# Early inputs in spare buffers, weight rounding mostly on GpSimd, y statistics by groups, and down sums kept in PSUM, in a fused cross-attention and feed-forward kernel

### Which function is being tuned?

```python
x = x + attention(layernorm(x), ctx, ctx)      # causal, scaled by 32 ** -0.5
y = layernorm(x)
gate, up = y @ w_gate.T, y @ w_up.T
out = x + (silu(gate) * up) @ w_down.T
```

### What was edited?

- The x and ctx of batch 1 are loaded at tick 21 into spare rooms, where before they were loaded into x_in and ctx_in once these were free.
- Five buffers take the weight pieces where six did; the loads are issued by SyncE, where ScalarE did it. GpSimd rounds three pieces of four, where it rounded every second one.
- The statistics of y are taken group by group (128 columns) as the attention output is added, where before they were taken by whole tiles in the tail; the tail's places of norm and transposes move, and y has a second buffer (odd tiles), so that it doesn't wait for the transpose of the tile just before.
- In SECOND the split queries and keys alternate between two buffers, and SyncE issues the fills that ScalarE did; its first group goes to the stacks without a copy.
- Where a step feeds two tiles (SECOND, LAST), the down products of all groups are summed in PSUM, and VectorE adds them to x once.
- Two unused matmuls a tick are put into three ticks of the overlap of FIRST and SECOND.

```diff
-Tail = namedtuple("Tail", "stats moments norm turned split")
-TAIL = Tail({(21, 0): (0,), (21, 1): (1,), (34, 1): (2,), (34, 2): (3,)}, {(22, 0): 0, (34, 2): 1},
-            {(30, 1): 0, (32, 1): 1, (35, 0): 2, (35, 2): 3}, {(31, 0): 0, (33, 0): 1, (35, 2): 2, (36, 1): 3},
+Tail = namedtuple("Tail", "moments norm turned split")
+TAIL = Tail({(22, 0): 0, (34, 1): 1},
+            {(30, 1): 0, (32, 1): 1, (35, 0): 2, (35, 1): 3}, {(31, 0): 0, (33, 0): 1, (36, 0): 2, (36, 1): 3},
             {(36, 2): 0, (37, 0): 1, (37, 1): 2, (37, 2): 3})
 TAIL_SECOND = TAIL._replace(split={(34, 1): 0, (35, 0): 1, (36, 0): 2, (36, 1): 3})
-TAIL_FIRST = Tail({(34, 1): (2, 3)}, {(34, 1): 1}, {(34, 2): 2, (35, 0): 3}, {(35, 0): 2, (35, 1): 3},
-                  {(35, 0): 2, (35, 2): 3})
+TAIL_FIRST = Tail({(34, 1): 1}, {(34, 2): 2, (35, 0): 3}, {(35, 0): 2, (35, 1): 3}, {(35, 0): 2, (35, 1): 3})
...
-W_BUFFERS = 6
+W_BUFFERS = 5
 GU_LO, DN_LO = 3, 2
 PIECES_READ = 33
+BATCH_1_READ = 21
...
-        first_y_ps = (None, None, *down_ps)
+        first_y_ps = (None, None, score_ps, turn_ps)
...
-            return isinstance(i, int) and i == 0 and g < FILLS
+            return i == 0 or (i, g) == (1, 0)
+        def split_buffer(i, g):
+            if i == 1 and g % 2 == 1:
+                return gu_lo[:, 2].rearrange("p u k n -> p (u k n)").rearrange("p (a n) -> p a n", a=4)
+            return split[:]
         def split_into(i, g):
-            return stacks[:, g % 2, 0:2].rearrange("p h q n -> p (h q) n") if direct(i, g) else split[:]
+            if direct(i, g):
+                return stacks[:, g % 2, 0:2].rearrange("p h q n -> p (h q) n")
+            return split_buffer(i, g)
...
+        def x_loaded(n):
+            return w_buffers[-1].rearrange("p (t d) -> p t d", t=2) if n == 1 else x_in
+        def ctx_of(n):
+            if n == 1:
+                room = p_parts[:].rearrange("p a b n -> p (a b n)").bitcast(F32)
+                return room[:, 0:2 * dim].rearrange("p (t d) -> p t d", t=2)
+            return ctx_in[:]
...
+        def adds(i, k, tile, step):
+            if len(step.fed) == 2:
+                before = 0 if i == 1 else 2 + groups * T_PAIR * (pairs - 1)
+                return before + tile - step.fed[0]
+            return 2 + groups * T_PAIR * (i - 2) + T_PAIR * k + tile
...
+        def y_buffer(step, tile):
+            if tile % 2 == 0:
+                return y_in[:]
+            return h_full[:, 1] if step is FIRST else v_rest[:].rearrange("p t h d -> p (t h d)")
...
+        def owner_of(n):
+            return 0 if n % 4 == 0 else 1
...
+            def load_batch_1():
+                sp.dma_start(x_loaded(1), row(x_batch, 1)).then_inc(x_in_loaded, 16)
+                sp.dma_start(ctx_of(1), row(ctx_batch, 1)).then_inc(ctx_loaded, 16)
+            def load_piece(n):
+                if n == pieces - 1:
+                    sp.wait_ge(in_normed, 4)
+                elif n >= W_BUFFERS:
+                    done, count = hi_rounded(n - W_BUFFERS)
+                    sp.wait_ge(done, count)
+                piece = order_read[n]
+                source = (gu_w[piece].rearrange("p u k n -> p (u k n)") if piece < h_tiles else
+                          dn_w[piece - h_tiles].rearrange("p h d -> p (h d)"))
+                sp.dma_start(w_buffers[w_buffer_of(n)], source).then_inc(w_loaded[w_buffer_of(n)], 16)
...
+                if n == 2:
+                    for buffer in stack_loaded[1]:
+                        sp.wait_ge(buffer, stack_count(1, FILLS - 1))
+                        sp.sem_inc(sp_passed, 1)
...
+                    if step is SECOND:
+                        fill_from(sp, i, filled_at(i, t - 2, step), 2)
...
+                for n in pieces_at(t - 1):
+                    if n + W_BUFFERS < pieces:
+                        load_piece(n + W_BUFFERS)
+                if t == BATCH_1_READ:
+                    load_batch_1()
...
+                            if a == 0 or len(step.fed) == T_PAIR:
+                                pe.wait_ge(down_free, 2 + adds(i, a, b, step) - behind + 1)
...
+                                   start=(c == 0 and (a == 0 or len(step.fed) == T_PAIR)),
+                                   stop=(c == 3 * per - 1 and (a == groups - 1 or len(step.fed) == T_PAIR)))
...
+                if step is FIRST and H_PAIR <= t < H_PAIR + OVERLAP - 1:
+                    keep_busy()
+                    keep_busy()
...
-            def y_stats_of(i, tile):
-                if tile % 2 == 0:
-                    dve.wait_ge(x_att_added, fills(i, 2 * tile + 4))
-                dve.bn_stats(y_stats[:, tile % 2, :], attended(i)[:, tile, :]).then_inc(y_stats_done, 1)
+            def y_stats_of(i, g):
+                dve.wait_ge(x_att_added, fills(i, g) + 1)
+                for n in range(2):
+                    dve.bn_stats(y_stats[:, n, g % 4, :], attended(i)[:, 2 * (g // 4) + n, (g % 4) * P:(g % 4 + 1) * P]
+                                 ).then_inc(y_stats_done, 1)
...
-                if tile != step.y_tiles[0]:
-                    dve.wait_ge(y_turned, tokens(i, tile))
-                dve.tensor_scalar(y_in[:], attended(i)[:, tile, :], y_moments[:, tile, 0:1],
+                elif step is FIRST:
+                    for owner in range(2):
+                        dve.wait_ge(w_hi_done[owner], rounded_by(owner))
+                if tile >= 2 and tile - 2 in step.y_tiles:
+                    dve.wait_ge(y_turned, tokens(i, tile - 1))
+                if tile == 1:
+                    dve.wait_ge(v_ready, 2 * batch(i, 2) + 1 if step.batches == 2 else 2 * batch(i, 0) + 2)
+                dve.tensor_scalar(y_buffer(step, tile), attended(i)[:, tile, :], y_moments[:, tile, 0:1],
...
-                n = sums(i, k, tile, step)
-                dve.wait_ge(down_done, n + 1)
-                if k:
-                    dve.wait_ge(down_free, 2 + n - len(step.fed) + 1)
+                if k < groups - 1 and len(step.fed) == 2:
+                    return
+                dve.wait_ge(down_done, sums(i, k, tile, step) + 1)
+                if k and len(step.fed) == T_PAIR:
+                    dve.wait_ge(down_free, 2 + adds(i, k, tile, step) - T_PAIR + 1)
...
+                    before = g - 2 if i == 1 else g - 1
+                    if (i, before) != (1, -1) and not direct(i, before):
+                        for j in range(4):
+                            act.wait_ge(stack_loaded[before % 2][j], stack_count(i, before))
...
-                if part == 2 and filled_at(i, t - 1, step) is not None:
+                if part == 2 and filled_at(i, t - 1, step) is not None and step is not SECOND:
...
-                    for n in pieces_at(t - 1):
-                        if n + W_BUFFERS < pieces:
-                            load_piece(n + W_BUFFERS)
...
```

More of the change, by code:

```diff
@@ L375, in build, with rounded_by, hi_rounded @@
             b.rearrange("p t d -> p (t d)") for b in (dn_raw[:], attended(1)[:, 0:2], attended(1)[:, 2:4], h_full[:], attended(0)[:, 0:2])]
-        assert len(w_buffers) == W_BUFFERS
-        made_early = {18: 0, 19: h_tiles, W_BUFFERS * 4 - 1: 1}
+        assert len(w_buffers) == W_BUFFERS + 1 and pieces % W_BUFFERS == 4
+        made_early = {pieces - 4: 0, pieces - 3: h_tiles, pieces - 1: 1}
         others = [n for n in range(pieces) if n not in made_early.values()]
         order_read = [made_early[n] if n in made_early else others.pop(0) for n in range(pieces)]
+        def owner_of(n):
+            return 0 if n % 4 == 0 else 1
+        def rounded_by(owner, count=None):
+            return sum(owner_of(n) == owner for n in range(pieces if count is None else count))
+        def hi_rounded(n):
+            return w_hi_done[owner_of(n)], rounded_by(owner_of(n), n + 1)
         def pieces_at(t):
@@ L408, in flat, with w_buffer_of, w_load_count @@
             return weights.rearrange("p u k n -> p (u k n)")
+        def w_buffer_of(n):
+            return W_BUFFERS if n == pieces - 1 else n % W_BUFFERS
+        def w_load_count(n):
+            return 16 if n == pieces - 1 else 16 * (n // W_BUFFERS) + 16
         def hi_weights(n):
@@ L548, in attention @@
                     load_batch(i, 1)
-                if t == 24 and step.batches == 2:
+                if t == 24 and step.batches == 2 and step is not FIRST:
                     load_batch(i, 2)
@@ L589, in store @@
                 for tile in step.fed:
-                    sp.wait_ge(down_free, 2 + sums(i, groups - 1, tile, step) + 1)
+                    sp.wait_ge(down_free, 2 + adds(i, groups - 1, tile, step) + 1)
                     sp.sem_inc(sp_passed, 1)
@@ L599, in _ @@
             load_batch(0, 1)
-            load_x(0, FIRST)
+            for n in range(W_BUFFERS):
+                load_piece(n)
+                if n == 1:
+                    load_x(0, FIRST)
             for t in ticks_of(FIRST):
                 attention(0, t, FIRST)
+                for n in pieces_at(t - 1):
```

(66 more changed lines are left out.)

45 lines of the change are left out of this document (20 added, 25 removed).

### Where does the old version spend its time?

The page is one execution under the profiler, slowest core; times in us unless marked ns, Lnnn a source line. Parts: engine busy times, 40 slices in busy tenths (PEclk is TensorE's granted clock), DMA queues, the critical chain, the costliest instruction groups (busy, mean ns, idle before and its releaser), DMA issues.

```text
span 1365.8 us, 23420 instructions
## 1 busy us (share of the span) xinstructions
PE 1308.3 (96%) x7678; PEld 1064.9 (78%) x7678; DVE 897.5 (66%) x2482; ACT 583.6 (43%) x1229; POOL 415.2 (30%) x397
## 2 busy tenths in 40 slices
PE   6598889999999999999999999999999999999998
PEld 3388777878788877888778877788788877778898
DVE  5666766777676766777667776777667675653433
ACT  6545435443444434554255434454245443431111
POOL 4458642233223322233123322232222331211111
PEclk9789999999999999999999999999999999999999
DMA  8688869787696957978497766879488784842353
GB/s 305 205 265 284 276 210 226 178 188 171 177 210 169 218 136 191 222 165 210 138 237 176 189 159 184 219 159 220 130 217 201 169 221 129 192 131 93 111 201 136
DMA packets 271574, 260.05 MB, mean 190 GB/s; under 512 B 183264, under 2 KB 213984, under 8 KB 271456
## 3 DMA queue, kind: packets, MB, share of 16 engines
q1 hardware_dynamic: 243040, 222.37, 62.2%
q10 hardware_dynamic: 28416, 36.20, 9.7%
HBM read 149.42 MB, written 20.97 MB: 125 GB/s over the span
## 4 chain that ended last, share of the span: by engine, by line
PE 86%; DVE 5%; POOL 2%; issue 2%; DMA 2%; ACTq 2%; ACT 2%; DVEq 0%; POOLq 0%; SPq 0%
PE gate_ps L775 25%; PE up_ps L775 24%; PE down_ps L754 24%; PE pv_ps L709 5%; PE score_ps L680 4%; PE turn_ps L650 2%; ACTq L424 1%; DMA x_in<-x_dram 1%; DVE x_pairs L960 1%; DMA stacks<-split 1%; PE pt_ps L691 1%; DVE y_in L876 1%; ACT probs L1040 1%; POOL gu_lo L1210 1%; PE up_ps L754 0%
## 5 line engine op out<-in xcount | busy, mean ns | idle before, releaser
L1203 POOL TENSOR_TENSOR h_lo<-h_full,h_hi 128x512 fp32r<-128x512 f32 (+1 forms) x144 | 170.4, 1183 | 518.8 <-ACT h_hi L1116 518.8
L1040 ACT ACTIVATE probs<-probs,neg_max 128x128 f32<-128x128 f32 (+1 forms) x512 | 208.7, 449 | 189.4 <-DVE neg_max L891 183.6
L1116 ACT ACTIVATE h_hi<-h_full 128x512 fp32r<-128x512 f32 (+1 forms) x144 | 84.2, 585 | 342.3 <-DVE h_full L950 338.2
L960 DVE TENSOR_TENSOR x_pairs<-x_pairs,down_ps 128x512 f32<-128x512 f32 x249 | 170.1, 684 | 83.2 <-PE down_ps L754 82.6
L775 PE MATMUL gate_ps<-yt_hi,gu_hi 128*128 128x512 f32 (+1 forms) x576 | 215.9, 375 | 8.3 <-DVE h_full L942 6.0
L775 PE MATMUL gate_ps<-yt_hi,gu_lo 128*128 128x512 f32 (+1 forms) x576 | 219.0, 380 | 0.0
L775 PE MATMUL up_ps<-yt_hi,gu_lo 128*128 128x512 f32 (+1 forms) x576 | 218.9, 380 | 0.0
L775 PE MATMUL gate_ps<-yt_lo,gu_hi 128*128 128x512 f32 (+1 forms) x576 | 213.1, 370 | 0.0
L775 PE MATMUL up_ps<-yt_hi,gu_hi 128*128 128x512 f32 (+1 forms) x576 | 212.9, 370 | 0.0
L775 PE MATMUL up_ps<-yt_lo,gu_hi 128*128 128x512 f32 (+1 forms) x576 | 212.3, 368 | 0.0
L891 DVE CUSTOM_DVE_ANT_0 probs<-score_ps,mask 128x128 f32<-128x128 f32 x480 | 152.1, 354 | 80.3 <-PE score_ps L680 78.7
(11 more groups left out here) (105 smaller groups left out, 1977.1 us busy)
## 6 DMA issues: line engine op xcount, KB each, us to landing
gu_lo<-gu_lo_dram SPq DMA_DIRECT2D x128, 512.0 KB, 4.6
dn_lo<-dn_lo_dram SPq DMA_DIRECT2D x64, 512.0 KB, 4.0
stacks<-split SPq DMA_DIRECT2D x360, 64.0 KB, 2.5
stacks<-split ACTq DMA_DIRECT2D x360, 64.0 KB, 3.1
x_in<-x_dram SPq DMA_DIRECT2D x16, 512.0 KB, 4.7
ctx_in<-ctx_dram SPq DMA_DIRECT2D x16, 512.0 KB, 5.8
gu_lo_dram<-gu_lo SPq DMA_DIRECT2D x16, 512.0 KB, 5.2
out_dram<-x_pairs SPq DMA_DIRECT2D x32, 256.0 KB, 4.4
```

The lines of the kernel that those rows point to most:

```text
L960: dve.tensor_tensor(x, x, down_bank(k, tile, step)[:], ALU.add).then_inc(down_free, 1)
L1040: act.activation(p, p, ACT.Exp, bias=neg_max[:, t % 2, tile:tile + 1], scale=-1.0).then_inc(exp_done, 1)
L1116: act.activation(h_hi[:, j % per, columns(step)], h_full[:, j % 2, columns(step)], ACT.Copy).then_inc(h_hi_done, 1)
L1203: pool.tensor_tensor(h_lo[:, j % per, columns(step)], h_full[:, j % 2, columns(step)], h_hi[:, j % per, columns(step)].bitcast(F32), ALU.s ...
```

### How long did it take before?

| what | value |
|---|---|
| median of 3 runs | 1367.64 us (1366.69 to 1371.48) |
| profiled execution: time, span | 1367.81 us, 1365.8 us |
| busy over the span: PE, DVE, ACT, POOL | 96%, 66%, 43%, 30% |
| PE without work, 0 to 80 us | 30.7 us |
| PE without work, 80 to 200 us | 16.1 us |
| PE without work, 200 to 1366 us | 10.9 us |
| mean DMA rate 0 to 40 us | 314 GB/s |

### What was expected?

TensorE was taken to set the time from 200 us on, leaving gains in the first 200 us and the tails. 6 + 4 + 2 + 4 + 4 - 1 = 19 us off 1367.6 gave about 1349 us, range 1339 to 1360 us.

### What happened to the run time?

New time over old: 0.9876, so faster.

| | kernel before | changed kernel |
|---|---|---|
| median (range) of 4 runs | 1367.16 us (1366.34 to 1371.48) | 1351.77 us (1348.14 to 1354.29) |
| ratio, 95% interval | | 0.9876 [0.9847, 0.9906] |
| profiled execution: time, span | 1367.81, 1365.8 us | 1353.10, 1351.1 us |
| PE without work 0 to 80, 80 to 200, from 200 us on | 30.7, 16.1, 10.9 us | 25.1, 12.5, 5.1 us |

What follows compares the result with a forecast made beforehand.

Steps and rivals of the forecast that it cites:

- the tails: Ends of steps: earlier statistics and second y buffer save 2 us in FIRST; later transposes save 4 us in later steps.
- The late load of batch 1: In FIRST: loading at tick 21 removes VectorE's wait for x_in and TensorE's 6.4 us wait behind it; 6 us gained.
- The granted clock: TensorE at 40 to 50 and 70 to 80 us: fewer stretches at the lower 1.2 GHz level; 4 us gained together.
- SECOND, 4 us: In SECOND: two split buffers remove ScalarE's 12.6 us wait for fills, most sums leave VectorE; 4 us gained.
- Extra work on GpSimd and VectorE: GpSimd's longer rounding and VectorE's smaller group statistics, with more instructions, cost perhaps 1 us.
- The rival: Before SECOND: late weights cause some 15 us of wait, smaller statistics delay VectorE; about 1377 us; slower had chance 0.04.

### Why was the prediction right, and which of its terms were not?

The main cause of the gain is the tail of the steps: y's statistics taken group by group, later transposes, and a second buffer for y. Put alone into the kernel before, this gave 1357.7 us, a ratio of 0.991 [0.989, 0.993], 12 of some 17 us (the changed kernel's ratio, 0.9876, is 17 us less than 1367 us). Taken out of the changed kernel it left 1363.5 us, a ratio of 0.997 [0.996, 0.998], so the rest of the change alone gives 4 us. The two tests agree. The forecast had priced it the other way round: 6 us for the tails, and 13 us for all the rest.

The forecast of 1349 us lay 2.8 us from the measured 1351.8 us, and the direction was right. But the sum came right by luck: terms that were too large and one that was too small made up for each other.

- **The late load of batch 1, forecast 6 us: nothing measured.** This is the step that failed. With the load late again the changed kernel took 1349.1 us (ratio 0.985 [0.983, 0.987]); 6 us more would have been a ratio of 0.992. By the traces FIRST ended 0.7 us later with it, and batch 1's normalized x_in was ready 0.9 us later. The stall of TensorE was real, 6.4 us before, and it goes; but what waits there, waits elsewhere. The stretch is filled with weights: the changed kernel moved 403 GB/s from 30 to 40 us, GpSimd waited 4.3 us for a piece, and the rstd of batch 1's x stands on GpSimd behind that piece. The timeline of the changed kernel there (GpSimd is POOL):

```profile
36.19 1.04 POOL L1329 CAST gu_hi<-x_pairs 128x1024 fp32r<-128x1024 f32 x1 [4.32 <-DMA x_pairs<-gu_dram]
...
37.47 1.04 POOL L1329 CAST dn_hi<-h_full 128x1024 fp32r<-128x1024 f32 x1 [0.24 <-DMA h_full<-dn_dram]
...
39.85 1.04 POOL L1329 CAST dn_hi<-gu_raw 128x1024 fp32r<-128x1024 f32 x1
...
40.85 0.71 POOL L1283 TENSOR_TENSOR in_rstd<-in_var,minus_half 128x2 f32<-128x2 f32 x1
...
41.59 1.69 DVE L959 TENSOR_SCALAR x_in<-x_pairs,in_moments,in_rstd 128x512 f32<-128x512 f32 x2 [3.21 <-POOL in_rstd L1283]
...
43.34 0.69 PE L746 MATMUL turn_ps<-ident,x_in 128*128 128x128 f32 x2 [4.14 <-DVE x_in L959]
```

  in_var was there at 37.4 us, and its rstd ran at 40.9 us. TensorE's stall of 6.4 us became one of 4.1 us. The forecast had noted that the same bytes must come and that DMA was at 354 GB/s, but it took off only 0.4 us for that. With half the pieces rounded on ScalarE again this wait of 4.1 us was gone as well, and the time stayed at 1350.8 us: ScalarE then waited 2.7 us for a piece, and TensorE 3.6 us for the work of ScalarE behind it. So the arrival of the weights stood ahead of TensorE's wait in both kernels, once by way of GpSimd and once by way of ScalarE; that it sets the length of FIRST wasn't tested, as no run moved fewer bytes. With the loads of the weights back on ScalarE too, besides the late load and the even rounding, FIRST ended 2.4 us later than in the changed kernel, but the total, 1355.6 us (ratio 0.989 [0.986, 0.992]), isn't clear of the changed kernel's.
- **The granted clock, 4 us: some 1.4 us by an estimate, and not by the added matmuls.** The clock did rise, from 0.50 to 0.66 in 40 to 50 us and from 0.50 to 0.87 in 70 to 80 us. But in the first of these TensorE was less busy than before (5.91 against 7.06 us), for it waited. And in the second it did other work, as FIRST ended 5.6 us earlier. Counted from the last split of y in FIRST, the granted clock of the next 10 us was 0.69 before and 0.83 in the changed kernel; between the levels 0.50 and 1.00 that is 6.2 and 3.4 us at the lower one, and half of the difference, 1.4 us, is the estimate of what was gained. The clock was 0.88 there without the added unused matmuls, and leaving these out gave 1352.7 us (ratio 0.988 [0.985, 0.991]), no difference. It was 0.86 in the kernel before with the tail alone, and 0.82 in the changed kernel with the tail undone: what raised it wasn't isolated, and what it gave is already in the prices of the other terms.
- **The tails, 2 us for FIRST and 4 us for the later ones: about 12 us by the two tests above, 9 to 10 us by the traces.** The six MIDDLE steps became 6.4 us shorter with the whole change, 5.0 us with the tail alone, and 7.0 us longer when it was undone; TensorE's waits for y_in, 0.94 us each, explain 5.6 us of that. The rest lies in FIRST (3.7 us with the tail alone, 1.2 us when undone) and SECOND (1 to 1.5 us). The mechanism was right; for the tails together the price was half of what the totals say. In FIRST the wait for y_in itself hardly shrank (5.5 us before, 5.1 us after, 4.9 us with the tail alone). What shrank is the stretch from the first transposes of y to its last split: 5.97 us before and 5.97 us with the tail undone, 4.27 us in the changed kernel and 4.28 us with the tail alone. These 1.7 us are near the 2 us of the forecast. The last split now comes ahead of the next head's work on ScalarE, where before it came behind it. The starts of the first transposes, kernel before and changed kernel (the last splits are at 74.82 and 69.23 us):

```profile
68.85 1.11 PE L723 MATMUL down_ps<-ident,y_in 128*128 128x128 f32 x4 [5.50 <-DVE y_in L876]
```

```profile
64.96 1.12 PE L824 MATMUL score_ps<-ident,y_in 128*128 128x128 f32 x4 [5.06 <-DVE y_in L994]
```

  In the tail, the statistics ahead of the moments took 1.4 us of VectorE's time by whole tiles, and 0.49 us by groups:

```profile
334.17 0.49 DVE L966 BATCH_NORM_STATS2 y_stats<-x_pairs 128x6 f32<-128x128 f32 x2
334.80 0.38 DVE L974 BATCH_NORM_AGGREGATE y_moments<-y_stats 128x2 f32<-128x24 f32 x2
...
336.50 0.54 DVE L994 TENSOR_SCALAR y_in<-x_pairs,y_moments,y_rstd 128x512 f32<-128x512 f32 x1
...
338.11 0.60 PE L824 MATMUL pt_ps<-ident,y_in 128*128 128x128 f32 x4
```

  With the tail undone, the same place of the step, with the transposes waiting:

```profile
336.97 0.70 DVE L967 BATCH_NORM_STATS2 y_stats<-x_pairs 128x6 f32<-128x512 f32 x1
...
338.17 0.69 DVE L967 BATCH_NORM_STATS2 y_stats<-x_pairs 128x6 f32<-128x512 f32 x1
...
340.26 0.55 DVE L987 TENSOR_SCALAR y_in<-x_pairs,y_moments,y_rstd 128x512 f32<-128x512 f32 x1 [0.21 <-POOL y_rstd L1281]
...
340.86 0.66 PE L824 MATMUL pt_ps<-ident,y_in 128*128 128x128 f32 x4 [0.93 <-DVE y_in L987]
```

  y is ready 2.9 us after the last statistics begin by groups (334.17 to 337.04) and 3.8 us after them by whole tiles (336.97 to 340.81). The group statistics cost VectorE more in all (30.7 us busy in 128 instructions, against 21.9 us in 32), off TensorE's path. Whole-tile statistics alone, or the early transposes alone, put back into the changed kernel left the MIDDLE steps without that wait (946.4 and 945.6 us for six, against 943.5 us): either one suffices against it.
- **SECOND, 4 us: 2.4 us in the trace.** With split buffers, fills and sums put back the kernel took 1353.7 us (0.990 [0.988, 0.991]), 3 us more by the ratios, less than the intervals of the two can tell apart. ScalarE's waits for the fills (12.6 us) went. In their place TensorE waits 5.7 us for the normalized x_in, because that pair of VectorE instructions came to run beside a long GpSimd instruction (below). SECOND took 121.0 us with two such meetings. Of the eleven profiled kernels, eight have the new buffers, fills and sums: SECOND took 118.8 to 122.5 us in the four with two meetings, and 115.4 to 119.8 us in the four with one. The three with the old ones had none, and took 122.4 to 123.4 us. So the change of SECOND may well be worth its 4 us and more, and be paid back in part by the meetings that it makes; what a meeting costs by itself wasn't tested.
- **Extra work on GpSimd and VectorE, 1 us of cost:** none could be seen.

The rival, a wait of 15 us before SECOND because five buffers and 18 pieces on GpSimd bring the weights late, didn't come: the last piece was rounded at 55.9 us, before it at 57.2 us.

### What carries over to other kernels?

Six small waits, once per step, in the stage where TensorE is 99% busy were worth more than the largest single stall of the start: the MIDDLE steps became 6.4 us shorter without them, while putting the cause of the 6.4 us stall back made FIRST only 0.7 us longer. Count a wait by how often it comes, and first where nothing else is waiting. A stall in a stage that several chains hold (weights arriving, rounding, statistics) is not the gain of removing its last link; look at what the next chain would let start, before pricing it. Test a bundle both ways, a part put alone into the old kernel and taken alone out of the new one: undoing one of two sufficient remedies shows little.

### What did the runs show of the hardware?

VectorE's two tensor_scalar instructions on float32 in SBUF (128x512 each), the normalization of x_in, took 1.00 to 1.42 us in SECOND, and 3.42 to 3.44 us where a GpSimd instruction of 2.5 us began about 0.6 us after the first of them. The changed kernel's timeline:

```profile
95.52 3.43 DVE L959 TENSOR_SCALAR x_in<-x_in,in_moments,in_rstd 128x512 f32<-128x512 f32 x2 [0.34 <-POOL in_rstd L1283]
96.14 2.52 POOL L1318 TENSOR_TENSOR gu_lo<-x_pairs,gu_hi 128x1024 fp32r<-128x1024 f32 x1
...
99.00 0.44 PE L746 MATMUL turn_ps<-ident,x_in 128*128 128x128 f32 x2 [2.88 <-DVE x_in L959]
```

The pair ended at 98.95 us, 0.3 us after GpSimd's instruction (98.66 us). Its second instruction began at 96.4 us, after GpSimd's, and took 2.56 us: it seems to have stood still until GpSimd was done, and TensorE waited 2.88 us for it. The Trainium skill, page "SBUF — State Buffer", section "Who interferes with whom", says that a VectorE instruction in a two-port mode, which tensor_scalar can enter, and a GpSimd instruction contend for one pair of ports, and that "Whoever issues first gets the shared pair for the whole instruction; the other fully blocks"; the rows agree with that rule. The order of starts can change with an edit far ahead of it: the second such pair of SECOND took 3.42 us in the changed kernel, and 1.41 us with batch 1 loaded late, an edit that lies in FIRST.

A piece of 128x1024 float32 took 1.04 us to round on GpSimd and 1.05 us on ScalarE, so that GpSimd was no worse a place for it.
